# Where one shift of tokens stands in the DMA queue, between global attention and two local layers

## The edit

The shift of batch 1 is taken out of the pipeline's step 1 and issued ahead of the small weights, behind the last batch's stores. It waits there for the turning of batch 0 on TensorE (`xT_ready`), since batch 1 goes into the same `x_slot`.

```diff
         @if_there
         def load_x(n):
-            if is_first(n):
+            if isinstance(n, int) and n <= 1:
                 return
             wait_apart(sp, x_written, n + 1, passed_sp)
             wait_apart(sp, xT_ready, n, passed_sp)
             shift_tokens(sp, x_slot, seq_tiles(work, n), x_loaded)
...
+        wait_apart(sp, xT_ready, 1, passed_sp)
+        shift_tokens(sp, x_slot, seq_tiles(work, 1), x_loaded)
         wait_apart(sp, y_taken, STEPS, passed_sp)
         load_small()
         load_attention()
```

## The program it belongs to

```python
def shift_token(t):
    t1, t2 = jnp.split(t, 2, axis=-1)
    t2 = jnp.pad(t2, ((0, 0), (1, 0), (0, 0)))[:, :-1]
    return jnp.concatenate([t1, t2], axis=-1)

def _layer(x, ...):
    h = shift_token(x)
    q, k, v = jnp.split(h @ wqkv, 3, axis=-1)
    ...                                   # to heads
    q, k = rotary_xpos(l2norm(q) * qs, l2norm(k) * ksc)
    x = x + local_attention(q, k, v) @ wo
    h = layernorm(shift_token(x)) * lg + lb
    a, g = jnp.split(h @ w1 + b1, 2, axis=-1)
    return x + (a * gelu(g)) @ w2 + b2

x = layernorm(x + global_attention(x))    # global_attention adds its own residual
y = x
for l in range(2):
    y = _layer(y, ...)
out = layernorm(x + y)
```

## The kernel as it stood

| | before |
|---|---|
| time, median of 3 runs (lowest to highest) | 3254.63 us (3250.75 to 3256.49) |
| the profiled execution's own time, and its span | 3256.86 us, 3255.0 us |
| mean granted TensorE clock in it | 0.988 |
| busy share PE, DVE, ACT, POOL | 95%, 72%, 70%, 55% |
| DMA queue of the kernel: share of 16 engines' span | 9.7% |
| start of batch 1's shift, from the span's start | 1906.38 us |

### One profiled run, no edit

One profiled execution on the slowest core, in us unless ns is written; L12 is line 12 of the kernel. 1 busy time (PEld: TensorE's weight loads), 2 busy tenths in 40 slices (PEclk: granted clock), 3 DMA queues, 4 the chain that ended last, 5 costly groups with the idle time before them and its releaser, 6 DMA issues.

```text
span 3255.0 us, 76103 instructions
## 1 busy us (share of the span) xinstructions
PE 3106.8 (95%) x25752; PEld 2160.3 (66%) x25752; DVE 2340.1 (72%) x4232; ACT 2283.3 (70%) x6196; POOL 1785.7 (55%) x2282
## 2 busy tenths in 40 slices
PE   7999999999999999999999968999999999999996
PEld 4666666666656656656666646777777777777775
DVE  5777767777767767767777756777777877777773
ACT  5666666666666666666666636777777778888884
POOL 2444344344444434434434457777777777777773
PEclk9999999999999999999999989999999999999998
DMA  5000000000000000000000011111111111222211
GB/s 119 6 11 4 8 12 10 2 12 11 1 12 11 5 9 11 11 3 11 8 1 8 11 46 37 37 36 35 35 35 36 37 44 47 49 49 48 48 47 40
DMA packets 95339, 81.54 MB, mean 25 GB/s; under 512 B 47539, under 2 KB 84413, under 8 KB 92989
## 3 DMA queue, kind: packets, MB, share of 16 engines
q1 hardware_dynamic: 95036, 77.80, 9.7%
HBM read 19.08 MB, written 8.39 MB: 8 GB/s over the span
## 4 chain that ended last, share of the span: by engine, by line
PE 75%; DVE 13%; DMA 4%; issue 4%; ACT 1%; SPq 1%; POOL 1%; DVEq 0%; ACTq 0%; POOLq 0%
PE bank L322 15%; PE bank L340 15%; PE bank L313 13%; PE bank L999 10%; PE bank L262 8%; DMA late<-x_mid 4%; PE bank L350 4%; PE bank L1091 2%; DVE rot_sin L1405 2%; DVE rot L1401 2%; PE bank L1035 2%; PE bank L1043 2%; DVE sumsq L1415 2%; DVE negmax L1432 1%; PE bank L1065 1%
## 5 line engine op out<-in xcount | busy, mean ns | idle before, releaser
L658 POOL TENSOR_SCALAR probs<-probs,rec 128x512 f32<-128x512 f32 x1024 | 696.3, 693 | 973.7 <-DVE rec L449 953.9
L598 ACT ACTIVATE probs<-bank,negmax 128x512 f32<-128x512 f32 x1024 | 692.3, 684 | 321.2 <-DVE negmax L444 300.7
L444 DVE TENSOR_REDUCE negmax<-bank 128x2 f32<-128x1024 f32 x512 | 623.0, 1217 | 370.4 <-PE bank L313 370.4
L322 PEld LDWEIGHTS bank<-ident,probs 128*128 128x128 f32 x4096 | 452.8, 141 | 227.0 <-issue 169.0
L322 PE MATMUL bank<-ident,probs 128*128 128x128 f32 x4096 | 573.9, 278 | 12.5 <-issue 9.9
L340 PE MATMUL bank<-probsT,v 128*64 128x512 f32 x2048 | 498.1, 607 | 0.9 <-DVE late L474 0.9
L313 PE MATMUL bank<-kT,qT 64*128 64x512 f32 x3072 | 465.1, 420 | 1.6 <-DVE kT L439 1.4
L592 ACT ACTIVATE probsT<-bank 128x512 f32<-128x512 f32 x512 | 305.8, 597 | 225.9 <-PE bank L322 225.9
L313 PEld LDWEIGHTS bank<-kT,qT 64*128 64x128 f32 x3072 | 268.3, 186 | 229.1 <-issue 124.8
L1560 POOL TENSOR_TENSOR rot<-rot,rot_sin 128x1024 f32<-128x1024 f32 x128 | 303.9, 2374 | 167.5 <-DVE rot_sin L1405 164.1
L453 DVE COPY probsT<-bank 128x512 f32<-128x512 f32 x512 | 351.2, 686 | 39.2 <-PE bank L322 24.7
(11 more groups left out here) (120 smaller groups left out, 5221.4 us busy)
## 6 DMA issues: line engine op xcount, KB each, us to landing
v_mix<-v SPq DMA_DIRECT2D x32, 512.0 KB, 4.6
v_mix<-v SPq DMA_DIRECT2D x32, 384.0 KB, 6.0
x_slot<-in_L_attn_x SPq DMA_DIRECT2D x16, 256.0 KB, 2.9
work<-in_L_attn_x SPq DMA_DIRECT2D x8, 512.0 KB, 7.3
work<-late SPq DMA_DIRECT2D x16, 256.0 KB, 2.4
resid<-late SPq DMA_DIRECT2D x16, 256.0 KB, 2.1
x_slot<-work SPq DMA_DIRECT2D x32, 128.0 KB
late<-x_mid SPq DMA_DIRECT2D x32, 128.0 KB
```

The costliest lines, as they stand in the source:

```text
L322: last = nc.tensor.transpose(bank[:, 4 + h, k * P:(k + 1) * P], probs[:, t, h, k * P:(k + 1) * P], ident[:, :])
L444: nc.vector.tensor_reduce(negmax[:, t, :], bank[:, 2 * (t % 2):2 * (t % 2) + 2, :], AX_X, ALU.max, negate=True).then_inc(max_ready, 1)
L598: last = nc.scalar.activation(probs[:, t, h, :], bank[:, 2 * (t % 2) + h, :], ACT.Exp, bias=negmax[:, t, h:h + 1], accum_out=sums[:, t, h: ...
L658: nc.gpsimd.tensor_scalar(probs[:, t, h, :], probs[:, t, h, :], rec[:, t, h:h + 1], 1.0, ALU.mult, ALU.mult).then_inc(normed, 1)
```

## A guess before measuring

The prediction took a chain of waits, no engine's throughput, to bound the kernel where the local layers fill their pipeline. From 3254.6 us it took off 6.1 and gave half a microsecond back: 3249.0 us, range 3244 to 3254.

## On the chip

New time over old: 0.9985, so close to no change.

The changed kernel takes 3248.45 us (median of 20 runs, 3244.4 to 3253.03) against 3253.44 us for the kernel before (20 runs, 3249.05 to 3258.66). The ratio is 0.9985, 95% interval 0.9978 to 0.9991: a gain of 4.9 us, between 2.9 and 7.2 us. (Global attention has 128 steps, 8 pairs of heads in 16 batches, and not 256; nothing here depends on it.)

The account below looks back on a forecast made before the run.

Parts of the forecast that it names:

- the change starts the shift 8.77 us earlier: On the DMA queue, batch 1's shift takes the place of the weights and starts 8.77 us earlier, at 1897.61 instead of 1906.38.
- the flight stays the same: The shift's three transfers take as long as before, so batch 1 lands near 1910.4 us.
- GpSimd, which doesn't look at batch 1, limits the gain to 6.1 us at the first keys: Batch 0's keys wait for GpSimd's first scaling, ready about 1917.06 us; they are turned then instead of 1923.19, 6.1 earlier.
- GpSimd's last scaling then holds the later turns: GpSimd's last scaling of batch 0's keys ends at 1922.67 us and holds the later turns to about the same gain.
- the clock gives back half a microsecond: TensorE's turns, spaced by GpSimd, may stay slow for longer, which takes half a microsecond off the gain.
- The way to a slower end: Thin turning keeps TensorE's clock low; some 10 us of dense projections and scores nearly double: about 3258 us, slower chance 0.05.
- the later weights harm nobody: The weights come some 9 us later, but nothing wants them before the output projection of batch 0, far behind.
- behind the filling of the pipeline the program only shifts: After the local layers' pipeline has filled, the rest of the program only shifts in time.
- The sum: For the whole kernel: 3254.6 less 6.1, with half a microsecond given back, makes 3249 us.

## Afterwards

### Why the prediction was nearly right, and which terms were mis-sized

The main cause of the gain: TensorE stood idle for 12.41 us until the shift of batch 1 had arrived, because the queue issued that shift behind nine small weights and a load of 768 KB that nothing needed yet. Put ahead of them, it is turned 11.16 us earlier, counted from attention's last store. Of these, 5.96 us reach the turning of batch 0's keys and 5.0 us the work behind it, and the time falls by 4.9 us (0.15%, interval 0.09% to 0.22%, from 3253.44 to 3248.45 us). The rest was never to be had by this change: TensorE now stands idle for 6.14 us ahead of batch 0's keys, and GpSimd, which works out the inverse norms of batch 0 and scales the keys by them, ends that wait.

Point by point:

- **That the change starts the shift 8.77 us earlier: right.** From the last store to the shift's issue it was 9.24 us, and is 0.47.
- **That the flight stays the same, so that batch 1 lands at 1910.4: wrong in size.** From issue to turning it took 10.41 us instead of 12.80; batch 1 came 2.4 us earlier than forecast. With the 768 KB alone put behind the shift, and the small weights left ahead of it, it took 11.37 us. It cost the forecast nothing, since the term lay off the path.
- **That GpSimd, which doesn't look at batch 1, limits the gain to 6.1 us at the first keys: right,** 5.96 us. It is shown and not only read: with the refinement of batch 0's inverse norms left out, the changed kernel turned the keys another 4.67 us earlier and took 3242.87 us, by the ratio 8.8 us less than the kernel before run beside it (3251.94). The same cut in the kernel before gave 3253.09 us against the same 3251.94, no difference beyond the interval (ratio 0.9991 to 1.0009).
- **That GpSimd's last scaling then holds the later turns: wrong in its reason.** The four scalings ended at 1920.04 us, and the last two turnings of keys began at 1920.61, after an idle wait of 0.74 us for ScalarE's copy of the queries. TensorE at the lower clock (granted 0.50 from 1914.60 to 1918.40 us) and that copy spaced the turns.
- **That the clock gives back half a microsecond: too small in the one trace, 0.95 us** (5.96 at the keys, 5.01 at the next projections). Its share in the change isn't settled: from the first keys to the next projections the profiled execution of before took 6.35 us and the changed one 7.30, but two other kernels, in which batch 1 arrived about as late as before, took 6.95 and 7.22. With 18 matmuls put into the new pause it was 6.78.
- **The way to a slower end, that the clock stays low through the dense projections: it didn't come.** The twelve projections took 3.04 us behind the thin turning, as long as before (3.06), and the first scores 1.10 us in both.
- **That the later weights harm nobody: right.** Counted from the last store they are issued 8.3 us later than before, from 1903.24 us on, and the output projection that first reads them starts at 1969.00.
- **That behind the filling of the pipeline the program only shifts: not in the profiled execution,** as the stretches below show.
- **The sum:** 3249.0 us was forecast, a gain of 5.6 us; 3248.45 was measured, a gain of 5.0 between the medians. That the times lie only 0.55 us apart is partly luck: the forecast started from the median of three runs of the kernel before, 1.2 us above that of 20 runs, and its gain was 0.6 us too large, so half of the first error was made good by the second.

The spans of the two profiled executions differ by 3.9 us, and that isn't the gain either. 2.63 us of it lie ahead of the last store, where nothing was changed. From the first turning of batch 0's probabilities to the turning of batch 2, the changed kernel's profiled execution then lost 2.4 us again: it took 19.74 us there at a granted clock of 0.74, the kernel before 17.32 us at 0.90. The changed kernel's profiled execution took 3252.93 us, among the slowest of its 20. In the changed kernel with the pause filled, or with the refinement left out, the same stretch took 18.0 us. Where the small weights stay ahead of the shift it took 17.05 us (the 768 KB alone put behind the shift) and 17.04 us (the kernel before with the refinement left out). So all three traces with the shift in front are longer here than all three with the small weights in front. Whether the change causes a part of that, or only chance does, one trace each can't settle. Here are the two stretches (their view's columns: stretch, length, busy time and count of PE, PEld, DVE, ACT, POOL, granted TensorE clock, DMA share, GB/s), before and then changed:

```profile
1942.65:1959.97 17.32, 14.62 (x206) 11.77 (x207) 7.75 (x13) 12.64 (x47) 12.01 (x17) 0.90 0.01 3
```

```profile
1935.00:1954.74 19.74, 17.27 (x207) 14.51 (x207) 7.89 (x13) 12.75 (x47) 14.72 (x18) 0.74 0.01 2
```

TensorE does nearly the same matmuls in both (207 and 206), and is busy 2.65 us longer at the lower clock. So a gain of 5 us isn't read from two spans but from rows between two common events, and from the median of many runs.

### What to carry to other kernels

Where a pipeline fills, look at what the queue issues ahead of the first input that an engine waits for: loads that are wanted tens of microseconds later belong behind it. What such a move is worth isn't the idle time that it takes away but the distance to the next releaser: find the operand that becomes ready second last (here GpSimd's unit vectors) and stop the sum there. Compare two traces from an event that the change can't touch, not from the span.

### What the runs showed of the hardware

The shift's flight of some 10 us is mostly one thin transfer. Behind the first 2 us of the shift, the transfers run on at 18 GB/s and a DMA share of 0.08 of 16 engines (1.3 engines), though up to 1903.24 us the queue has issued nothing else. Here are two stretches of the changed kernel, in the columns above; the second row is the first 2 us of the shift, in which attention's last store of 256 KB, issued 0.47 us ahead of it, is still under way:

```profile
1898.00:1904.00 6.00, 5.71 (x15) 3.28 (x15) 6.00 (x12) 2.77 (x5) 3.42 (x2) 0.72 0.08 18
1894.98:1897.00 2.02, 0.00 (x0) 0.00 (x0) 0.18 (x1) 0.00 (x0) 2.02 (x2) 1.00 0.65 197
```

The kernel before shows the same 18 GB/s and 0.08 in the last 6 us of its flight (1912.5 to 1918.5), and so does the kernel with the shift behind the small weights. The Trainium skill, "DMA: Bandwidth & Descriptors", section "Why a DMA increments its semaphore by 16 and not by 1", says that a transfer is spread over the largest number of engines up to 16 that divides the slowest dimension of both its sides, and that 127 partitions therefore go to one engine. The trace fits it: the middle transfer of `shift_tokens` has 127 partitions, and about one engine of 16 is busy. At 18 GB/s its 127 KB would take some 7 us (an estimate). A shift split into partition counts that divide well wasn't tried; behind this change batch 1's arrival no longer ends the wait for the keys.

TensorE's clock fell within a burst of thin work. With 18 matmuls put into the new pause of the changed kernel, these ran at 0.24 us each at a granted clock of 1.00. The first turning of four behind them took 0.63 us in all, and 1.9 us later the same operation took 1.08, at a granted clock of 0.50, the lower of the two levels (1.2 and 2.4 GHz). The Trainium skill, "TensorE: Matmul & The Clock Gate", Part 1, calls the lower level the default, which activity lifts. The traces agree in that the clock fell in the empty pause (granted 0.50 from 1911.00 to 1914.60 us in the changed kernel, and 1.08 us for the first turning behind it) and stood at the upper level through the filled one (1.00, and 0.63 us for the same turning). Behind the filled pause it fell in the thin turning, after 1.96 us of idle time that GpSimd ended; whether the idle time or the thin work brought it down, this one trace can't tell.
